# The reciprocals of the softmax sums move from VectorE to GpSimd, as a power of minus one

## The edit

The reciprocal of VectorE is removed. GpSimd takes the waits that stood ahead of it and raises the sums to the power of minus one, against a constant of 16 columns that is set with the other late constants; its product with the contexts follows.

```diff
+    MONE = sb("MONE", CT * QUAD)
@@
     def pool_late(pool):
         pool.memset(ONES[:, :], 1.0).then_inc(s_late, 1)
+        pool.memset(MONE[:, :], -1.0).then_inc(s_late, 1)
@@
-        pool.wait_ge(s_late, 4 + EXPERTS + SLOT_TILES + TILES)
+        pool.wait_ge(s_late, 5 + EXPERTS + SLOT_TILES + TILES)
@@
-        def dve_sums(dve, i):
-            dve.wait_ge(s["drained"], place["ctx", i] + 1)
-            if i:
-                dve.wait_ge(s["done"], i)
-            dve.reciprocal(RC[:, :], CN[i % 2].rearrange("p (n e) -> p n e", e=32)[:, :, DH]).then_inc(s["rcp"], 1)
-
         def pool_context(pool, i):
             b, g = groups[i]
+            pool.wait_ge(s["drained"], place["ctx", i] + 1)
+            if i:
+                pool.wait_ge(s["done"], i)
+            pool.tensor_tensor(RC[:, :], CN[i % 2].rearrange("p (n e) -> p n e", e=32)[:, :, DH], MONE[:, :], ALU.pow).then_inc(s["rcp"], 1)
             pool.wait_ge(s["rcp"], i + 1)
@@
                 for st, e in sched:
-                    if st - 4 in start[1:]:
-                        dve_sums(dve, start.index(st - 4) - 1)
                     for u in e["units"]:
                         dve_unit(dve, u)
```

## What the kernel has to compute

```python
# causal attention, on layernorm(x)
attn = jnp.einsum('bhqd,bhkd->bhqk', Q, K) * SCALE
attn = jnp.where(causal, attn, -jnp.inf)
attn = jax.nn.softmax(attn, axis=-1)
out = jnp.einsum('bhqk,bhkd->bhqd', attn, V)
# attention of the FFN block, run twice
scores = jnp.einsum('bqhd,bkhd->bhqk', q, k) / jnp.sqrt(jnp.float32(dh))
attn = jax.nn.softmax(scores, axis=-1)
ctx = jnp.einsum('bhqk,bkhd->bqhd', attn, v).reshape(b, s, d)
x = x + ctx @ Wo + bo
# then the experts on layernorm(x); at the top level:
x = x + attn_a(layernorm(x)); x = x + ffn(layernorm(x))
x = x + attn_b(layernorm(x)); x = x + ffn(layernorm(x))
```

## Baseline

| | |
|---|---|
| time, median of three runs (lowest, highest) | 2306.3 us (2302.19, 2309.43) |
| profiled execution: its own time, its span | 2307.81 us, 2306.1 us |
| busy over the span: PE, DVE, ACT, POOL | 2006.8, 1817.8, 1591.3, 303.6 us |
| in 600 to 1080 us (full attention): PE, DVE, ACT, POOL | 469.16, 462.69, 420.95, 14.97 us of 480 |
| granted TensorE clock, whole span; 600 to 1080 us | 0.924; 1.00 |
| VectorE waiting ahead of the reciprocals, for the context copy (L893) | 48.0 us, 3 times, longest 16.5 |
| VectorE waiting ahead of the maxima, 600 to 1050 us, for L751 | 12.7 us, 33 times |

### One profiled run, no edit

The page is one execution under the profiler, slowest core; times in us unless marked ns, Lnnn a source line. Parts: engine busy times, 40 slices in busy tenths (PEclk is TensorE's granted clock), DMA queues, the critical chain, the costliest instruction groups (busy, mean ns, idle before and its releaser), DMA issues. The chain is left out here.

```text
span 2306.1 us, 36674 instructions
## 1 busy us (share of the span) xinstructions
PE 2006.8 (87%) x13647; PEld 675.8 (29%) x13647; DVE 1817.8 (79%) x2253; ACT 1591.3 (69%) x3222; POOL 303.6 (13%) x555
## 2 busy tenths in 40 slices
PE   3688999973999999999997959469999999999887
PEld 2232222230222222222225844312222222222375
DVE  4578888836999999999943459499999999998333
ACT  2277788860788888888882523228888888888633
POOL 2121110113000000000003045410000000000122
PEclk8689999985899999999997979769999999999889
DMA  4510000004300000000011100231000000001011
GB/s 108 74 43 2 1 2 1 2 9 64 42 1 2 1 2 1 1 1 1 1 38 51 32 15 1 43 52 20 1 1 2 1 2 1 2 1 38 5 57 54
DMA packets 52464, 44.78 MB, mean 19 GB/s; under 512 B 6815, under 2 KB 47436, under 8 KB 52300
## 3 DMA queue, kind: packets, MB, share of 16 engines
q1 hardware_dynamic: 50252, 38.39, 8.3%
q0 software_dynamic: 2048, 4.20, 0.6%
HBM read 14.52 MB, written 7.86 MB: 10 GB/s over the span
## 5 line engine op out<-in xcount | busy, mean ns | idle before, releaser
L823 DVE TENSOR_REDUCE MX<-PS 128x2 f32<-128x1024 f32 (+2 forms) x1344 | 1526.9, 1180 | 154.5 <-PE PS L751 94.6
L880 ACT ACTIVATE AR<-PS 128x512 f32<-128x512 f32 (+2 forms) x2688 | 1349.0, 590 | 221.1 <-PE PS L771 219.4
L751 PE MATMUL PS<-KT,QT 48*128 48x512 bf16 (+3 forms) x2688 | 857.4, 396 | 109.4 <-DVE MX L823 60.6
L771 PE MATMUL PS<-QT,KT 51*128 51x512 bf16 (+2 forms) x2688 | 802.0, 379 | 60.9 <-DMA QT<-AR 18.4
L784 PE MATMUL PS<-AR,V 128*9 128x512 f32 (+3 forms) x5376 | 689.8, 585 | 3.2 <-ACT AR L880 2.2
L771 PEld LDWEIGHTS PS<-QT,KT 51*128 51x128 bf16 x2688 | 203.3, 95 | 796.5 <-ACT AR L880 646.7
L751 PEld LDWEIGHTS PS<-KT,QT 48*128 48x128 bf16 x2688 | 188.7, 94 | 357.0 <-DVE MX L823 302.8
L802 ACT COPY AR<-PS 12x512 bf16<-12x512 bf16 x48 | 27.5, 574 | 149.3 <-PE PS L794 149.3
L784 PEld LDWEIGHTS PS<-AR,V 128*9 128x9 f32 x5376 | 80.1, 88 | 161.4 <-issue 136.2
L842 POOL CAST MP<-NM 128x16 bf16<-128x16 f32 x48 | 9.5, 199 | 781.2 <-DVE NM L830 781.2
L869 POOL TENSOR_TENSOR XH<-AR,RC 128x128 f32<-128x128 f32 x48 | 19.5, 407 | 606.4 <-PE PS L771 481.2
(11 more groups left out here) (198 smaller groups left out, 1278.2 us busy)
## 6 DMA issues: line engine op xcount, KB each, us to landing
KT<-AR SPq DMA_DIRECT2D x144, 64.0 KB
QT<-AR SPq DMA_DIRECT2D x72, 64.0 KB
QT<-AR SPq DMA_DIRECT2D x24, 192.0 KB
QT<-in_L_ffn_W_dram SPq DMA_DIRECT2D x2, 2048.0 KB, 9.5
AR<-slot_in_dram SPq DMA_DIRECT2D x12, 256.0 KB, 4.2
slot_out_dram<-AR SPq DMA_DIRECT2D x48, 64.0 KB, 1.5
W2S<-in_L_ffn_W_dram SPq DMA_DIRECT2D x8, 256.0 KB, 4.5
slot_in_dram<-QT SPq DMA_DIRECT2D x1, 1536.0 KB, 7.5
```

Of the source, the lines that this page charges most:

```text
L751: ins = pe.matmul(dst, q, k, start=True, stop=not diagonal)
L771: pe.matmul(dst[:, lo:CHUNK], k, q, start=True, stop=True).then_inc(s["filled"], 1)
L823: dve.tensor_reduce(mx_[:, i % 2, tt, 2 * pair:2 * pair + 2, part], src, AX.X, ALU.max).then_inc(s["max"], 1)
L880: act.activation(dst, bank(bank_of[n])[:, lo:CHUNK], ACT.Exp, scale=SCALE).then_inc(s["drained"], 1)
```

## Timing with the edit

The kernel needs nearly the same time, 0.5% more.

| | before | after |
|---|---|---|
| time, median of 13 runs each (lowest, highest) | 2304.3 us (2296.8, 2309.43) | 2314.86 us (2308.51, 2321.55) |
| ratio to before, 95% interval | | 1.005 (1.0034 to 1.0066), so 8 to 15 us slower |
| profiled execution: its time, its span | 2307.81, 2306.1 us | 2319.76, 2318.0 us |
| granted TensorE clock | 0.924 | 0.922 |

The page of the kernel after: its busy times, and from its costliest groups the new power and the masks of the causal attention (in a group: busy us, mean ns of one | idle us before, with its releaser). Lines behind the change have moved: L751 of before is L753, L823 is L825, L854 is L856, L816 is L818, L784 is L786; L864 is the power.

The account below looks back on a forecast made before the run. The prediction took VectorE's back-to-back maxima to bound the steady full attentions. Its terms, -6 for freed slots, +8 for exposed ends and +1 for masks, were summed to +3 us: 2309.5 us, range 2302 to 2317.

Parts of the forecast that it names:

- no change within 0.3%: Whole kernel: the likeliest case, 2309.5 us, with a chance of 0.68.
- a chance of 0.22 for slower: Whole kernel: slots return as waits for TensorE or ScalarE, causal mask delays reach TensorE in full; 2323 us, chance 0.22.
- -6 for the reciprocals taken from VectorE: Attention groups: each removed reciprocal returns its 0.15 us slot, about 5 us in 32 full groups, 1 in 16 causal.
- +8 for the power where it is exposed: Ends of the three attentions: GpSimd's 2.93 us power replaces a 0.25 us reciprocal, some 2.6 us longer each.
- +1 for masks that start later: Causal attention: six or seven GpSimd masks delayed 1 to 2 us behind the product, mostly absorbed by value matmuls' slack.
- sets the pace: Steady full attentions: VectorE's maxima run back to back, 18 in 21.29 us, two units giving the step its 2.37 us.

## Afterwards

### Why the prediction held its range and missed one term

The prediction was 2309.5 us, with a range of 2302 to 2317, no change within 0.3% as its likeliest case and a chance of 0.22 for slower. The kernel takes 2314.86 us, 0.5% more than before (ratio 1.005, 1.0034 to 1.0066): inside the range, but outside the 0.3% of its likeliest case. The sum had three terms: -6 for the reciprocals taken from VectorE, +8 for the power where it is exposed, +1 for masks that start later. They add to +3, so 2309.3 rather than 2309.5. Without the -6 they give +9 and 2315.3 us. That the range held in spite of the wrong gain is owed to its width, not to the mechanism.

**The main cause of the loss: the power at the ends of the three softmax attentions.** GpSimd's power of 16 sums takes 2.91 us where VectorE's reciprocal took 0.25. At the end of an attention nothing is left to run beside it: the context is copied out, the power runs, the product follows, the block ends, and only then the next block's transpose or projection can start. TensorE's idle time ahead of the next block's first weight load grew from 5.32 to 8.02 us at the third end, and each of the three ends grew by 2.7 us, 8.1 in all. With the power at these ends alone, 3 of 48, the kernel took 1.0046 (1.0027 to 1.0065) of the time before; with the other 45 on GpSimd and the three put back on VectorE, 1.0012 (0.9987 to 1.0036). This term of the sum, +8, was right, in size and place; it could be had from one row of another power of the same shape, 2.93 us.

On the power's price, the Trainium skill (GPSIMD Engine Reference, Engine selection) says that GpSimd is about twice as slow as VectorE in elementwise add, multiply or maximum with two inputs. It says nothing there of a power, and no run here sets one operation beside itself on both engines. What the traces show is the price of this exchange: 2.91 us for the power against 0.24 for the reciprocal of the same 128x16, twelve times.

**The step that failed: in the steady part of the full attentions VectorE "sets the pace", so each removed reciprocal gives back its slot of 0.15 us, -6 in all.** It gave back nothing in the full attentions: a group (512 queries of four heads, in 16 steps of 128 keys) takes 39.29 us with the reciprocal and without it, and over 15 groups of either attention TensorE's starts moved against those of the kernel before by no more than 0.01 us. The pace is set by a ring of TensorE and ScalarE: scores of the first head, their exponential, the scores of the fourth head, which wait for that exponential's bank, the value matmuls, and then the next step, 2.37 us in all. With the maxima taken over half the keys VectorE's busy time fell from 308.30 to 183.75 us of 320, and the group stayed at 39.29 us. With shorter value matmuls, which are in the ring, the step fell from 2.37 to 2.26 us and the kernel to 2261.12 us in one run, and there VectorE became the limit. So it was a close second, 0.11 us per step behind, 96% busy, with its reductions shown end to end and TensorE's weight loads shown waiting for it; and still taking its reciprocals away won nothing.

What misled was a reading of two true things. The maxima stood "18 in 21.29 us", 1.18 each, with no idle time shown, and 2 x 1.18 is the step's 2.37. But VectorE can start one 1.13 us after the other, as the kernel with shorter value matmuls shows (two in 2.26 us). A row lasts 1.21 to 1.23 us in both kernels, so rows that start 1.13 us apart overlap by 0.09; in the kernel before every second one starts 0.02 us after the end of the one ahead, and this slack doesn't show as an idle gap in a merged row. The reductions kept the ring's time, and not the ring theirs: with half the keys they still came two in 2.37 us (1.52 and 0.85 us apart). And TensorE's weight load does wait 0.39 us for VectorE, but the load of the fourth head's scores, right behind it, waits for ScalarE, and that wait ends last.

The Trainium skill (Perfetto Trace Analysis, Identifying the Most-Contended Engine) takes the busy share of VectorE, ScalarE and GpSimd, but not TensorE's, for a fair measure of how close an engine is to its limit, and says to optimize the most occupied engine first. The trace agrees with the measure: VectorE, the highest of the three, was at 96% in the steady stretch, and 2.26 of 2.37 us is 95%. It doesn't agree with the advice: taking away 40% of VectorE's busy time there (308.30 to 183.75 us) left the time of a group as it was.

**The masks of the causal attention, +1.** The mechanism was right: a mask that follows the product in GpSimd's order starts later, by 2.1 us in the one case that was followed (3.96 us from one mask to the next against 1.90), and part of that is absorbed. What reaches TensorE is 1.6 us of waits: its value matmuls wait 2.0 us for masks in both kernels with the power in the middle and 0.4 in those without. That the kernel ends later by these 1.6 us is not shown. Whether the causal attention won some of this back by VectorE's free slots isn't settled: its end moved by -3.6 to +1.9 us between traces, also where its program was the same.

The three ends make 8.1 us, and with the masks' waits counted in full 9.7; the measured loss is 8 to 15. The two profiled executions differ by 11.9 us. Beside the ends, the kernel after fell back by 0.7 us in the causal attention, gained 1.5 in the preparation of the second and fell back by 4.5 from the end of the second to the third's first group, in stretches of loads and gathers. That last figure was 2.7 with the power at the ends alone and 0.8 with it in the middle alone. No run here ties it to the change, and its cause stays open.

### What to carry to other kernels

Moving work off an engine that is 96% busy pays only if that engine is in the ring that repeats: follow one period from a matmul to the same matmul of the next step and see which wait ends last, and don't take back-to-back rows or a wait that another one outlasts for proof. Work moved to a slow, idle engine can be all but free in the middle of a pipeline, where nothing needs it soon (45 of 48 powers: 1.0012, not told apart from nothing), and costs its full time at each end, where nothing overlaps; give the last piece to the fast engine. Here that hybrid only brings the kernel back to where it was, as the freed slots are worth nothing.

### What the runs showed of the hardware that was not expected

A power on GpSimd took 2.90 to 2.93 us in all its 48 places, whether VectorE beside it reduced from PSUM without a pause or stood idle, and a group's reductions beside it ended at the same time as without it. The norms' powers in the kernel before took 1.03 us for 4 columns, 1.69 for 8 and 2.93 for 16. Rows of VectorE's reductions can overlap: where VectorE sets the pace they last 1.21 to 1.23 us and start 1.13 us apart, so a run without a gap is not yet a VectorE at its limit. The reduction behind a reciprocal, followed in one group, started 0.06 us later than without the reciprocal (with the lag between the traces taken off), lasted 1.17 us against 1.23, and ended within 0.01 us of the same time; why its row is shorter isn't shown.
